# The first group's x, adaln and keys by token halves, with a new order of loads, mask tables and mask copies

### Which function is being tuned?

```python
def _adaln(x, c, norm_w, scale_w, scale_b, shift_w, shift_b):
    sc = jax.nn.silu(c)
    shift = sc @ shift_w.T + shift_b
    scale = jnp.clip(sc @ scale_w.T + scale_b + 1.0, 0.1, 10.0)
    norm = jnp.maximum(jnp.linalg.norm(x, axis=-1, keepdims=True) * x.shape[-1] ** (-0.5), EPS)
    h = x / norm * norm_w
    return h * scale[:, None, :] + shift[:, None, :]
...
# _attention: q, k, v from one product, scores * 16 ** -0.5, key mask (a fully masked row gets 0), softmax, projection
# _mlp: silu(h1) * h2 with 1024 hidden columns each, product back to 256
x = x + _attention(_adaln(x, c, ...), attention_mask, qkv_w, proj_w, proj_b)
x = x + _mlp(_adaln(x, c, ...), mlp_w1, mlp_b1, mlp_w2, mlp_b2)
```

### What does the change do?

x is laid out by partition on the host, so that one partition's part of a group is contiguous. The first group's x is loaded as two halves on two queues, ahead of the modulation weights, which are loaded in two parts; the layer's other weights are issued when the scale weights have landed. Powers, norms, transposes, adaln and keys of the first group go by halves of 256 tokens. The first mask table comes before the first half of the keys, the second between the halves, and ScalarE copies both. The large memset moves from VectorE to GpSimd.

```diff
--- before.py
+++ after.py
@@ loads, on SP @@
                 if is0(g):
-                    sp.dma_start(x1[:], x_v[0]).then_inc(x_first_loaded, 16)
+                    sp.dma_start(x1[:, 0:2], x[0][:, 0:2]).then_inc(x_first_loaded[0], 16)
                     return
...
             load_x(0)
+            sp.dma_start(mod_sb[:, 1], mod_w[:, 1]).then_inc(shift_w_loaded, 16)
             sp.dma_start(vec[:], vecs).then_inc(vec_loaded, 16)
             sp.dma_start(mask_raw[row_tile(0), :], mask).then_inc(mask_first_loaded, 16)
+            sp.wait_ge(mod_loaded, 16)
             load_w(0)
@@ TensorE @@
+            def first_x_transposed(h):
+                for t in (2 * h, 2 * h + 1):
...
+                    for c in range(CK):
+                        last = pe.transpose(first_xt(h)[:, c, (t % 2) * P:(t % 2 + 1) * P],
+                                            x_nrm[:, t, c * P:(c + 1) * P], ident[:])
+                last.then_inc(xt_done, 1)
+
+            def first_k_proj(h):
+                pe.wait_ge(h1_lo_done, h + 1)
+                half = slice(h * GTOK // 2, (h + 1) * GTOK // 2)
+                for c in range(CK):
+                    last = product(k_bank(0, c)[:, half], wk, h1, slice(c * P, (c + 1) * P), half, CK)
+                    if h == 1:
+                        last.then_inc(k_done, 1)
...
-            keep_warm(10)
-            modulation()
-            x_transposed(0)
-            keep_warm(3, ps_a[:, 3, 0:P])
+            keep_warm(9)
+            modulation(0)
+            first_x_transposed(0)
+            modulation(1)
+            first_x_transposed(1)
+            keep_warm(2)
             mask_table(0)
-            keep_warm(3, ps_a[:, 3, 0:P])
+            keep_warm(2)
+            pe.wait_ge(wk_lo_done, 1)
+            first_k_proj(0)
             mask_table(1)
-            pe.wait_ge(wk_lo_done, 1)
-            k_proj(0)
+            first_k_proj(1)
@@ ScalarE @@
+            act.dma_start(x1[:, 2:4], x[0][:, 2:4]).then_inc(x_first_loaded[1], 16)
             act.dma_start(cond[:], cond_t).then_inc(cond_loaded, 16)
-            act.dma_start(mod_sb, mod_w).then_inc(mod_loaded, 16)
+            act.dma_start(mod_sb[:, 0], mod_w[:, 0]).then_inc(mod_loaded, 16)
...
+            def mask_copy(i):
+                act.wait_ge(mask_tab_done, i + 1)
+                act.activation(mask_add[:, i * (NT // 2):(i + 1) * (NT // 2), :],
+                               ps_c[:, i, :].rearrange("p (n k) -> p n k", k=SEQ), ACT.Copy).then_inc(mask_tab_copied, 1)
+
+            def first_h1_parts():
+                for h in range(2):
+                    half = slice(h * GTOK // 2, (h + 1) * GTOK // 2)
+                    act.wait_ge(h1_full, h + 1)
+                    act.activation(h1_hi[:, :, half], h_full[:, :, half], ACT.Copy).then_inc(h1_hi_done, 1)
+                    mask_copy(h)
+                    if h == 0:
+                        qk_split_hi(1)
...
             x_squares(0)
-            qk_split_hi(0)
             x_norms(0, (2, 3))
             modulation_shift()
-            qk_split_hi(1)
+            qk_split_hi(0)
+            first_h1_parts()
             w_split_hi(1)
-            h1_parts(0)
             x_squares(1)
@@ GpSimd @@
+            pool.memset(v_m[:], 0.0).then_inc(v_zeroed, 1)
...
+            def first_x_power(h):
+
+                pool.wait_ge(x_squared, 2 * h + 2)
+                pool.tensor_tensor(x_pow[:, 2 * h:2 * h + 2], x_ssq[:, 2 * h:2 * h + 2], neg_half[:, 2 * h:2 * h + 2], ALU.pow)\
+                    .then_inc(x_powed, 1)
...
-            x_power(0)
+            first_x_power(0)
+            first_x_power(1)
             pool.wait_ge(mod_step, 2 * CK + 2)
             qk_split_lo(0)
             pool.wait_ge(h1_lo_done, CK)
             qk_split_lo(1)
             x_power(1)
             w_split_lo(1)
@@ VectorE @@
-            dve.memset(v_m[:], 0.0).then_inc(zeroed, 1)
...
+            def first_scaled(h):
+                dve.wait_ge(xt_done, h + 1)
+                dve.tensor_tensor(half_seqs(h_full[:, :, token_half(h)]), half_seqs(first_xt(h)), half_by_seq(scale_w, h),
+                                  ALU.mult).then_inc(h1_scaled, 1)
...
             cond_silu_()
+            first_x_clamp(0)
+            x_norms_first()
+            first_x_clamp(1)
             dve.wait_ge(vec_loaded, 16)
             dve.tensor_scalar(scale_b1[:], vec[:, SCALE_B:SCALE_B + CK], 1.0, None, ALU.add).then_inc(mod_step, 1)
+            modulation_scale()
+            modulation_norm()
+            first_scaled(0)
             masks()
-            modulation_scale()
-            x_clamp(0)
-            x_norms_first()
-            modulation_norm()
-            adaln_scaled(0, ps_a, xt_done, h1_scaled)
-            adaln_shifted(0, h1_scaled, h1_full)
-            h1_second(0)
+            first_shifted(0)
+            first_scaled(1)
+            first_second(0)
+            first_shifted(1)
+            first_second(1)
             dve.tensor_scalar(half_b1[:], vec[:, MLP_B1:MLP_B1 + FJ], 0.5, None, ALU.mult).then_inc(half_b1_ready, 1)
-            mask_copy(0)
-            mask_copy(1)
             mask_rows()
             x_clamp(1)
             first_k_copy()
@@ host @@
-        "x": np.asarray(x).reshape(BATCH * SEQ, C),
+        "x": np.asarray(x).reshape(GROUPS, TILES, P, C).transpose(0, 2, 1, 3),
```

More of the change, by code:

```diff
@@ L49, in block_kernel @@
 def block_kernel(nc, x, cond_t, mask, weights, proj_w, mod_w, vecs, rows, out):
-    x_v = x.rearrange("(g t p) c -> g p t c", g=GROUPS, t=TILES)
     out_v = out.rearrange("(n p) c -> n p c", p=P)
@@ L169, in block_kernel @@
         cond_silu, mod_done, heads_ready = sem("cond_silu"), sem("mod_done"), sem("heads_ready")
+        shift_w_loaded, v_zeroed = sem("shift_w_loaded"), sem("v_zeroed")
         zeroed = sem("zeroed")
         half_b1_ready, cond_tanh_done = sem("half_b1_ready"), sem("cond_tanh_done")
-        x_first_loaded, x_loaded, x_squared, x_powed = sem("x_first_loaded"), sem("x_loaded"), sem("x_squared"), sem("x_powed")
+        x_first_loaded = [sem("x_first_loaded_0"), sem("x_first_loaded_1")]
+        x_loaded, x_squared, x_powed = sem("x_loaded"), sem("x_squared"), sem("x_powed")
         x_inverted, x_normed, x_biased = sem("x_inverted"), sem("x_normed"), sem("x_biased")
@@ L217, in wait_x @@
             if is0(g):
-                eng.wait_ge(x_first_loaded, 16)
+                eng.wait_ge(x_first_loaded[0], 16)
+                eng.wait_ge(x_first_loaded[1], 16)
             else:
@@ L238, in q_bank, with first_xt @@
             return ps_c[:, c, :] if is0(g) else ps_a[:, c, :]
+        def first_xt(h):
+            return ps_a[:, 2 - 2 * h:4 - 2 * h, 0:GTOK // 2]
         def x1t_bank(g, c):
@@ L265, in load_x @@
                     sp.wait_ge(x_biased, TILES * g)
-                sp.dma_start(x_in[:], x_v[g]).then_inc(x_loaded, 16)
+                sp.dma_start(x_in[:], x[g]).then_inc(x_loaded, 16)
             def load_w(s):
@@ L324, in keep_warm, with modulation @@
                     pe.matmul(dst, ident[:], ident[:], start=True, stop=True)
-            def modulation():
+            def modulation(s):
                 pe.wait_ge(cond_silu, 1)
[L328 to L335, removed]
+                pe.wait_ge((mod_loaded, shift_w_loaded)[s], 16)
+                for m in range(CK):
+                    for k in range(CK):
+                        last = pe.matmul(ps_m[:, s, m * BATCH:(m + 1) * BATCH],
+                                         mod_sb[:, s, k, m * P:(m + 1) * P], cond[:, k, :],
+                                         start=(k == 0), stop=(k == CK - 1))
+                last.then_inc(mod_done, 1)
+            def first_x_transposed(h):
+                for t in (2 * h, 2 * h + 1):
+                    if h == 0:
+                        pe.wait_ge(x_first_normed, t + 1)
+                    else:
+                        pe.wait_ge(x_normed, t - 1)
+                    for c in range(CK):
[9 more added lines that the diff above has]
+                        last.then_inc(k_done, 1)
             def exp_table():
@@ L363, in x_transposed @@
                     pe.wait_ge(exp_tab_ready, 1)
-                elif not is0(g):
+                else:
                     pe.wait_ge(pt_first, TILES * (g - 1))
@@ L367, in x_transposed @@
                 for t in range(TILES):
[L368 to L371, removed]
+                    pe.wait_ge(x_normed, TILES * g + t + 1 - TILES // 2)
                     for c in range(CK):
@@ L781, in x_squares @@
             def x_squares(g, tiles=range(TILES)):
-                wait_x(act, g)
                 if not is0(g):
+                    wait_x(act, g)
                     act.wait_ge(xt_done, CK * g)
-                    act.wait_ge(x_inverted, g)
+                    act.wait_ge(x_inverted, g + 1)
                 for t in tiles:
+                    if is0(g):
+                        act.wait_ge(x_first_loaded[t // 2], 16)
```

(48 more changed lines are left out.)

### What did one profiled run look like?

One profiled execution on the slowest core, in us unless ns is written; L12 is line 12 of the kernel. 1 busy time (PEld: TensorE's weight loads), 2 busy tenths in 40 slices (PEclk: granted clock), 3 DMA queues, 4 the chain that ended last, 5 costly groups with the idle time before them and its releaser, 6 DMA issues.

```text
span 262.8 us, 7071 instructions
## 1 busy us (share of the span) xinstructions
PE 256.2 (97%) x2980; PEld 217.3 (83%) x2980; DVE 186.6 (71%) x295; ACT 155.0 (59%) x314; POOL 98.4 (37%) x95
## 2 busy tenths in 40 slices
PE   7999899999999999999999999999999999999996
PEld 7979787887787879897878889897878889988895
DVE  5765877499889867546989786546988776266653
ACT  5637584658679673654588774654586753155440
POOL 1384376607565534124077415024065521130000
PEclk9979999999999999999999999999999999999999
DMA  6953200000200000003000001000000000100002
GB/s 224 364 146 120 84 4 5 2 2 0 82 2 1 2 0 17 28 22 100 2 2 0 2 0 39 4 22 21 4 2 0 2 0 22 60 0 2 0 0 80
DMA packets 6798, 9.69 MB, mean 37 GB/s; under 512 B 1008, under 2 KB 5360, under 8 KB 6768
## 3 DMA queue, kind: packets, MB, share of 16 engines
q1 hardware_dynamic: 6480, 8.70, 10.1%
q10 hardware_dynamic: 288, 0.56, 0.6%
HBM read 7.15 MB, written 2.10 MB: 35 GB/s over the span
## 4 chain that ended last, share of the span: by engine, by line
PE 90%; DVE 4%; ACT 3%; issue 1%; POOL 1%; DVEq 0%; POOLq 0%; ACTq 0%
PE ps_m L316 31%; PE ps_m L619 13%; PE ps_a L316 10%; PE ps_c L316 5%; PE ps_c L566 4%; PE ps_a L529 4%; PE ps_a L511 3%; PE ps_c L543 3%; PE ps_a L619 2%; PE ps_c L619 2%; PE ps_c L324 2%; PE ps_c L552 2%; PE ps_a L431 1%; PE ps_a L373 1%; PE ps_c L491 1%
## 5 line engine op out<-in xcount | busy, mean ns | idle before, releaser
L316 PE MATMUL ps_m<-h_hi,w_hi 128*128 128x512 f32 x116 | 49.7, 428 | 0.0
L316 PE MATMUL ps_m<-h_lo,w_hi 128*128 128x512 f32 x116 | 45.6, 393 | 0.0
L316 PE MATMUL ps_m<-h_hi,w_lo 128*128 128x512 f32 x116 | 45.5, 392 | 0.0
L930 ACT ACTIVATE g_hi<-gate 128x512 fp32r<-128x512 f32 x32 | 20.3, 636 | 36.5 <-DVE gate L1425 36.5
L1058 POOL TENSOR_TENSOR s_sb<-s_sb,s_max 128x1024 f32<-128x1024 f32 x12 | 23.5, 1955 | 28.8 <-DVE s_max L1376 28.8
L1417 DVE SCALAR_TENSOR_TENSOR gate<-ps_m,vec,gate 128x512 f32<-128x512 f32 x28 | 20.9, 747 | 13.0 <-PE ps_m L316 11.7
L1080 POOL TENSOR_TENSOR g_lo<-gate,g_hi 128x512 fp32r<-128x512 f32 x11 | 14.2, 1295 | 39.8 <-ACT g_hi L930 39.8
L619 PE MATMUL ps_m<-w_hi,g_hi 128*128 128x256 f32 x96 | 27.8, 289 | 0.0
L619 PE MATMUL ps_m<-w_lo,g_hi 128*128 128x256 f32 x96 | 27.0, 281 | 0.0
L619 PE MATMUL ps_m<-w_hi,g_lo 128*128 128x256 f32 x96 | 27.0, 281 | 0.0
L316 PEld LDWEIGHTS ps_m<-h_hi,w_hi 128*128 128x128 f32 x116 | 21.8, 188 | 5.7 <-issue 0.6
(11 more groups left out here) (188 smaller groups left out, 622.9 us busy)
## 6 DMA issues: line engine op xcount, KB each, us to landing
out<-y SPq DMA_DIRECT2D x16, 128.0 KB, 1.7
x_in<-x SPq DMA_DIRECT2D x3, 512.0 KB, 3.9
gate<-weights SPq DMA_DIRECT2D x2, 512.0 KB, 6.0
y<-weights SPq DMA_DIRECT2D x2, 512.0 KB, 5.2
w_raw<-weights SPq DMA_DIRECT2D x2, 512.0 KB, 3.8
w_raw<-weights SPq DMA_DIRECT2D x3, 256.0 KB, 5.5
x<-x SPq DMA_DIRECT2D x1, 512.0 KB, 4.1
s_sb<-mod_w ACTq DMA_DIRECT2D x1, 512.0 KB, 4.9
```

Source lines behind the costliest of these rows:

```text
L316: last = pe.matmul(dst, lhs[a][:, k, lhs_at], rhs[b][:, k, rhs_at], start=(k == 0 and (a, b) == PARTS[0]), stop=(k == n - 1 and (a, b) == ...
L930: act.activation(g_hi[:, j, :], gate[:, j % 2, :], ACT.Copy).then_inc(g_hi_done, 1)
```

### What were the times without the change?

| what | us |
|---|---|
| median of 3 runs (lowest to highest) | 264.02 (263.16 to 264.75) |
| profiled execution: its own time, its span | 264.57, 262.8 |
| TensorE, VectorE, ScalarE, GpSimd busy, share of the span | 97%, 71%, 59%, 37% |
| x of the first group: issued, first square starts | 0.74, 4.85 |
| first power of the squares (GpSimd), four tiles at once | 6.71 to 7.74 |
| scaled, shifted, low part of group 0 (VectorE), two channel halves each | 9.85 to 13.72 |
| each mask table copy (VectorE, two in 1.28) | 0.64 |
| squares of group 1 (ScalarE) | 12.91 to 14.51 |
| power of group 1 (GpSimd), 1.02 long | 15.04 |
| first copy of the keys (VectorE) | 17.23 |

### What was expected?

Bound: the engine chain to the first key product, then when queries and values finish. 1.8 us less 1.15 leaves 0.65; between a cancelling 1 us stall and up to 1 us gain, it took 0.6: 263.4 us (262.1 to 264.9).

### What happened to the run time?

The kernel now needs 2.0% more time.

The changed kernel took 268.80 us (268.57 to 269.08, four runs) beside 263.59 us for the kernel before: ratio 1.0202, interval 1.017 to 1.0235. It is about 5.2 us slower. Its profiled execution took 269.08 us, with a span of 267.3 us. The ratios are on record, each against the executions of the kernel before that ran beside it; they are not quotients of the medians given here.

What follows compares the result with a forecast made beforehand.

Steps and rivals of the forecast that it cites:

- the slow stretch again, only earlier: After the keys begin: granted clock 0.50 for 3.3 us as before, then 1.00, only starting earlier.
- the sum: Front to values: 1.8 us gained less 1.15 for the table leaves 0.65; a 1 us stall would take it all.
- a gain of up to 1 us: Keys: a shorter slow-clock stretch would give this, each slow key product costing about 0.2 us more.
- The start of the keys: End of the front: first key product at about 12 us instead of 13.87, 1.6 to 2 us earlier.
- The queries: After the keys: queries start near 17.3 us, 0.7 to 1 us earlier.
- The value weights: Before the values: weights ready at about 21 us, TensorE wants them at 20; a stall of about 1 us.
- The table between the key halves: Second mask table, 1.15 us, stands between the key halves, where before it ran in a wait.
- The strongest way to the other side: Value-weight stall nearer 3 us than 1, with the clock held at half again behind it: 265.8 us.

Runs made afterwards that it cites:

- the other order: Changed kernel with both mask tables ahead of the keys and both mask copies behind the rounded halves of h: 267.95 us, ratio 1.0109.
- the condition first: Changed kernel with the small condition load issued ahead of the x half on ScalarE's queue: 266.23 us, ratio 1.0109.

### Why was the prediction wrong?

The prediction was 263.4 us (262.1 to 264.9), a small gain; the kernel took 268.8 us against 263.6, 5.2 us slower.

- **The main cause is TensorE's clock.** In the changed kernel the granted clock was 0.50 from about 8.3 to 18.5 us; in the kernel before only for 3.3 us, from 13.9. With five identity products put into two early waits of TensorE, and nothing else changed, the clock stayed at full and the time was 265.53 us instead of 268.80: 3.3 of the 5.2 us.
- **The loads bring it on.** The small condition load was put behind 256 KB of x on ScalarE's queue. Its tanh started at 5.78 us instead of 3.43, the squares behind it at 5.95 instead of 4.85, and TensorE idled for 1.21 us and 0.71 us where before it idled for less than 0.1 and 0.15. Most of the first of these is no fault of the loads: the warming products, cut from ten to nine and each faster in that execution, ended 0.79 us earlier. The new loads alone, on the kernel before with its ten warming products, took 268.57 us with the second wait alone (0.80 us); with four identity products behind the modulation they took 264.87. All twelve executions of the kernels with the new loads and these waits open (the change, the loads alone, the other order) took 267.0 to 269.1 us, and none of the twenty of the changed kernel with them filled took over 266.8. The Trainium skill ("TensorE: Matmul & The Clock Gate", What's actually happening) says that the array's clock is at full or half rate by how busy TensorE has recently been. The trace agrees in this, that its rows show 1.00 and 0.50 and that the 0.50 came behind the waits.
- **The step that failed:** "the slow stretch again, only earlier". It was taken to be 3.3 us long as before. It was about 10 us, and it began 7 us ahead of the keys instead of with them, behind two waits of TensorE that the sum did not hold at all: it counted what the new loads bring x, and not what they take from the condition and the squares behind it. The sum let this stretch only shorten, for a gain of up to 1 us; it grew to three times its length.
- **The start of the keys was put at about 12 us.** It was 15.50 us. Even at full clock it was 13.13 us, 0.7 us earlier than in the kernel before and not 1.8: the squares could start only behind the late tanh on ScalarE, 0.8 us (5.66) to 1.1 us (5.95) later than the 4.85 of the kernel before, though they need no condition. The queries, forecast for 17.3 us, started at 17.34 us at full clock, by luck: the keys came 1.1 us later than forecast, and the slow stretch that was to lie over them did not come.
- **The value weights: right in size.** A wait of about 1 us for them was forecast. It was 0.84 us, and 5.2 us lay between the end of the second table (19.55) and the values (24.75), as the sum had it from a mask copy, a rounding, four squares, a power and a subtraction. Moving the tables ahead of the keys and the copies behind the halves of h gave back 1.2 us (265.53 to 264.32) with the clock held, and 0.85 us (268.80 to 267.95, overlapping ranges) without.
- **The table between the key halves: the size held at full clock,** 1.15 us; the first table took 1.97 us at the half clock, which the forecast had at full.
- **The strongest way to the other side** named a long wait for the value weights with a slow clock behind it. The clock was the right suspect at the wrong place: it fell about 16 us ahead of the end of that wait, which stayed short.

Of the 5.2 us, 3.3 are the clock and 1.2 the order, both by medians. The 0.7 us that are left were not isolated, and most of them may be the base: measured against the median of 264.1 us that the kernel before had beside the experiments, the loss is 4.7 us and 0.2 us are left. With both repaired, the kernel took 264.3 us, so the gain that was forecast did not appear even then; why not is open, as its values start 1.2 us earlier (19.78 against 20.99 us). Why the half clock lasts 3.3 us in one execution and 10 us in another is open too.

### What carries over to other kernels?

Before loads are reordered, list for each queue what is now behind a large transfer, and which engine has its first instruction waiting for it: a 32 KB load that all engines' starts hang on goes ahead of 256 KB that is needed at the same time. Where a start-up has filler products that end just as real work begins, any delay of that work opens a gap in TensorE, and the cost can be, not the gap of about 1 us, but 10 us of products at half clock behind it; size the filler again with each change of the loads. Look at the clock row of the first slices first, and check it by the duration of a step that both kernels have.

### What did the runs show of the hardware that was not expected?

- A short idle stretch can be followed by a long half clock: 0.80 us of idle in the kernel with the new loads alone was followed by about 10 us of it, and the steps behind it (products and transposes with hardly a gap) didn't bring the clock back sooner. It need not be: with the two early waits filled TensorE idled for 0.59 and 0.83 us later on, and the clock stayed at 1.00.
- A recorded clock of 1.00 can be wrong: with the condition first, the profiled execution shows 1.00 throughout while its table took 1.97 us. Of the four executions of the changed kernel two have a mean granted clock of 0.981 and 0.974 and two of 1.00, and all took 268.6 to 269.1 us. The Trainium skill ("TensorE: Matmul & The Clock Gate", Seeing it yourself) warns that the recorded clock events on trn2 aren't fully to be trusted; this run agrees.
- The start of a kernel shows the same: the record says 1.00 there, yet the 20 rows of warming products in the kernel before took 4.63 us, 0.23 us each, as at half clock: elsewhere eight such rows took 1.90 us at 0.50 (0.24 each) and six took 0.83 us at 1.00 (0.14 each).
- GpSimd's large memset (1.81 us from 1.42 us) held a small VectorE copy that began beside it: 1.59 us for the 128x128 cast that takes 0.22 us in the kernel before.

```profile
1.42 1.81 POOL L1081 MEMSET v_diag<- 128x2048 f32 x1
...
1.71 1.59 DVE L1223 CAST ident_r<-ident 128x128 fp32r<-128x128 f32 x1
```

  It cost nothing that the trace shows, since VectorE still had its constants ready by 4.2 us. The Trainium skill ("SBUF — State Buffer", Who interferes with whom) says that VectorE's copies and casts can enter a mode that takes the port pair shared with GpSimd, and that whoever issues first then blocks the other for its whole instruction. The rows agree: the memset began first and ended at 3.23 us, the cast at 3.30 us.
